# Attention product with the probabilities as loaded weights, in a gated cross-attention layer

**Profiler page.** The page is one execution under the profiler, slowest core; times in us unless marked ns, Lnnn a source line. Parts: engine busy times, 40 slices in busy tenths (PEclk is TensorE's granted clock), DMA queues, the critical chain, the costliest instruction groups (busy, mean ns, idle before and its releaser), DMA issues.

```text
span 1113.4 us, 27947 instructions
## 1 busy us (share of the span) xinstructions
PE 1009.8 (91%) x10466; PEld 896.9 (81%) x10466; DVE 733.0 (66%) x1446; ACT 564.2 (51%) x1000; POOL 564.2 (51%) x588
## 2 busy tenths in 40 slices
PE   2157999999999999999999999999999999999977
PEld 2026788898888888888888888888888888888866
DVE  1157766676777766676777766677777676766732
ACT  2013555555556555555555555565565555555443
POOL 2005455555655555555555555556555565655422
PEclk9587999999999999999999999999999999999998
DMA  8711111101111111111111111111111111100000
GB/s 160 165 45 60 36 43 50 47 32 54 52 42 52 52 38 52 44 32 52 45 49 52 52 38 52 33 42 52 42 52 52 51 39 54 35 25 12 11 29 10
DMA packets 56703, 53.72 MB, mean 48 GB/s; under 512 B 4962, under 2 KB 56274, under 8 KB 56658
## 3 DMA queue, kind: packets, MB, share of 16 engines
q1 hardware_dynamic: 55522, 52.04, 16.1%
q10 hardware_dynamic: 1136, 1.05, 0.3%
HBM read 42.56 MB, written 10.52 MB: 48 GB/s over the span
## 4 chain that ended last, share of the span: by engine, by line
PE 80%; DVE 8%; ACT 4%; SPq 3%; issue 2%; DMA 1%; POOL 1%; DVEq 0%; POOLq 0%; ACTq 0%
PE y L1146 17%; PE i L1122 16%; PE s L1050 9%; PE i L1134 4%; PE i L963 4%; PE y L963 4%; PE s L1034 4%; PE i L973 4%; PE y L982 3%; PE y L973 3%; PE y L1098 3%; PE o L1063 3%; PE s L1027 2%; PE o L1072 2%; DVE XT_lo L723 2%
## 5 line engine op out<-in xcount | busy, mean ns | idle before, releaser
L441 POOL TENSOR_TENSOR T<-T,top 128x512 f32<-128x512 f32 x256 | 263.7, 1041 | 175.2 <-DVE top L707 175.2
L448 POOL TENSOR_TENSOR H_lo<-hf,H_hi 128x512 fp32r<-128x512 f32 x128 | 165.1, 1290 | 142.6 <-ACT H_hi L587 142.6
L698 DVE SCALAR_TENSOR_TENSOR T<-s,rstd,bias 128x512 f32<-128x512 f32 x256 | 187.1, 742 | 5.1 <-PE s L1034 3.3
L707 DVE TENSOR_REDUCE top<-T 128x4 f32<-128x512 f32 x256 | 171.1, 680 | 3.1
L1050 PE MATMUL s<-ident,T 128*128 128x128 f32 x1024 | 153.9, 279 | 10.8 <-POOL T L441 10.8
L533 ACT ACTIVATE PT<-s 128x512 f32<-128x512 f32 x256 | 149.7, 600 | 25.9 <-PE s L1050 25.9
L778 DVE SCALAR_TENSOR_TENSOR hf<-r,val,i 128x512 f32<-128x512 f32 x128 | 95.4, 745 | 89.1 <-ACT i L578 89.1
L1146 PE MATMUL y<-wf_hi,H_lo 128*128 128x256 f32 x512 | 152.6, 298 | 1.5 <-POOL H_lo L448 1.5
L1122 PE MATMUL i<-XT_lo,wi_hi 128*128 128x256 f32 x512 | 146.4, 286 | 0.3
L1122 PE MATMUL i<-XT_hi,wi_lo 128*128 128x256 f32 x512 | 143.6, 280 | 0.0
L1122 PE MATMUL i<-XT_hi,wi_hi 128*128 128x256 f32 x512 | 143.6, 280 | 0.0
(11 more groups left out here) (138 smaller groups left out, 2344.7 us busy)
## 6 DMA issues: line engine op xcount, KB each, us to landing
CT<-ctx_t SPq DMA_DIRECT2D x32, 256.0 KB, 2.8
XL<-x_t SPq DMA_DIRECT2D x32, 256.0 KB, 3.1
XS<-x SPq DMA_DIRECT2D x32, 256.0 KB, 3.0
X<-x SPq DMA_DIRECT2D x32, 256.0 KB, 3.4
out<-X SPq DMA_DIRECT2D x32, 256.0 KB, 2.2
MB<-mask_scratch SPq DMA_DIRECT2D x32, 128.0 KB, 3.1
bias_scratch<-bias_row SPq DMA_DIRECT2D x1, 2048.0 KB, 24.7
ffn_stage<-wi_t ACTq DMA_DIRECT2D x1, 1024.0 KB, 5.1
```

The costliest lines, as they stand in the source:

```text
L441: nc.gpsimd.tensor_tensor(T[:, b, j, :, :], T[:, b, j, :, :], top[:, b, j, :].unsqueeze(2).broadcast_to([P, 4, SEQ]), ALU.subtract).then_i ...
L448: nc.gpsimd.tensor_tensor(HS[1][:, 2 * n:2 * n + 2, :], hf[:, n % 2, :].rearrange("p (f t) -> p f t", f=2), HS[0][:, 2 * n:2 * n + 2, :].b ...
L698: nc.vector.scalar_tensor_tensor(out=T[:, b, j, :, :].rearrange("p i k -> p (i k)"), in0=s_bank[j][:, :], scalar=rstd1[:, par, b:b + 1], i ...
L707: nc.vector.tensor_reduce(top[:, b, j, :], T[:, b, j, :, :], AX_X, ALU.max).then_inc(top_done, 1)
```

**Timings so far.**

| | before |
|---|---|
| time, median of 3 (us) | 1115.6 (1114.15 to 1115.76) |
| the profiled execution: time, span (us) | 1115.17, 1113.4 |
| TensorE busy | 1009.8 us, 91%, 10466 matmul records |
| TensorE weight loads busy | 896.9 us, 81% |
| VectorE, ScalarE, GpSimd busy | 733.0, 564.2, 564.2 us |
| mean granted clock of TensorE | 0.972 |

**Task.**

```python
q = (dst @ Wq.T).reshape(B, T_q, H, D_K)          # dst = layernorm(x)
k = (src @ Wk.T).reshape(B, T_k, H, D_K)
v = (src @ Wv.T).reshape(B, T_k, H, D_K)
scores = jnp.einsum('bqhd,bkhd->bhqk', q, k) + bias[None]
scores = jnp.where(mask, scores, -1000000000.0)
attn = jax.nn.softmax(scores, axis=-1)
out = jnp.einsum('bhqk,bkhd->bqhd', attn, v).reshape(B, T_q, H * D_K)
return out @ Wo.T
...
x = x + jnp.tanh(g_xattn[0]) * xattn(ctx_1024, _layernorm(x), mask, ...)
x = x + jnp.tanh(g_ffn[0]) * ffn(_layernorm(x), ...)   # 256 -> 1024 -> 256, two low-rank experts
```

**Modification.** The operands of `attend` change places. The block of `PT` of a head (128 keys by 128 queries) becomes the loaded weight, and 17 columns of `V` of that head (16 values and one column of ones) are streamed. The result has queries on partitions and lies where `normalise` reads it, so the copy to `OE` on ScalarE, the four transposes on TensorE and their two semaphores go, and `normalise` waits for `attend` itself.

```diff
@@ vector: normalise
-                dve.wait_ge(tok_done, 2 * g + b + 1)
+                dve.wait_ge(av_done, 8 * g + 4 * b + 4)
                 by_head = o_bank[:, :].rearrange("p (h e) -> p h e", e=2 * DK)
@@ tensor: attend
                 for i in range(4):
                     head = 8 * (i // 2) + 2 * j + i % 2
-                    last = nc.tensor.matmul(o_bank[32 * i:32 * i + 32, j * SEQ:(j + 1) * SEQ],
-                                            V[:, par, b, head, :], PT[:, j, i * SEQ:(i + 1) * SEQ],
-                                            start=True, stop=True)
+                    at = (4 * j + i) * 2 * DK
+                    last = nc.tensor.matmul(o_bank[:, at:at + DK + 1], PT[:, j, i * SEQ:(i + 1) * SEQ],
+                                            V[:, par, b, head, 0:DK + 1], start=True, stop=True)
                 last.then_inc(av_done, 1)
-
-            def attended_by_token(group, b):
-                g, par, half = group
-                pe.wait_ge(oe_done, 2 * g + b + 1)
-                for j in range(NBANK):
-                    last = nc.tensor.transpose(o_bank[:, j * SEQ:(j + 1) * SEQ], OE[:, j * SEQ:(j + 1) * SEQ],
-                                               ident[:, :])
-                last.then_inc(tok_done, 1)
@@ tensor: step
                     transpose_scores(near[-2], 1, 3)
-                    attended_by_token(near[-2], 0)
...
-                if near[-2]:
-                    attended_by_token(near[-2], 1)
@@ scalar
-            def attended(group, b):
-                g, par, half = group
-                act.wait_ge(av_done, 8 * g + 4 * b + 4)
-                if from_group(2 * g + b, 1):
-                    act.wait_ge(tok_done, 2 * g + b)
-                act.activation(OE[:, :], o_bank[:, :], ACT.Copy).then_inc(oe_done, 1)
@@ scalar: step
-                if near[-2]:
-                    attended(near[-2], 1)
...
                     exps(near[-1], 1, 0)
-                    attended(near[-1], 0)
                     exps(near[-1], 1, 1)
```

More of the change, by code:

```diff
@@ L143, in flamingo_layer @@
         PT = sb("PT", [P, NBANK, 512])
-        OE = sb("OE", [P, 512])
         recip = sb("recip", [P, H])
@@ L236, in flamingo_layer @@
         av_done = sem("av_done")
-        oe_done = sem("oe_done")
-        tok_done = sem("tok_done")
         recip_done = sem("recip_done")
@@ L1304 @@
     result = run(nc, [arrays], core_ids=[0])
-    return result.results[0][_OUT]
+    return np.ascontiguousarray(result.results[0][_OUT])
```

**After the run.** Change in run time: +8.4%.

The changed kernel takes 1209.2 us (median, 1207.5 to 1211.9) beside 1115.7 us before: ratio 1.0837, 95% interval 1.0813 to 1.086, or +93.5 us. The profiled execution has a span of 1207.3 us. TensorE is busy 1133.3 us (94%) with 10210 matmul records, its weight loads 1093.0 us (91%), ScalarE 532.9 us; the mean granted clock is 0.929, where it was 0.972.

What follows compares the result with a forecast made beforehand. TensorE was taken to bound the kernel, busy 388.61 of 400 us. 205 - 55 - 27 = +123 us, less at most about 20 us for gaps, became +105 us expected: 1220 us, 8 in 10 between 1172 and 1262.

Steps and rivals of the forecast that it cites:

- Each record would cost about 0.10 us: Changed attends: each of 2048 records loads a whole 128x128 block, the load sets the pace; 0.10 us each, 205 us.
- The attends before cost 55 us: Attends before the change: eight overlapping matmul records, 0.21 us an attend, 256 attends at 55 us.
- The transposes give back 27 us: Four transposes removed per sequence on TensorE: about 0.11 us each, 0.43 us together, 27 us for 64 sequences.
- the longer attends fill gaps of TensorE of at most 20 us: Part of the longer attends falls where TensorE waited for ScalarE or VectorE; gives back at most about 20 us.
- the 30.6 us that the prediction named: Steady part of the kernel before: a group of two sequences takes about 30.6 us.
- The clock was taken as 1.00 throughout: Steady part read at a granted clock of 1.00; load cost scaled to full clock; no clock term in the sum.
- Strongest way to end not slower: Full loads 48 ns each, 98 us for 2048, 16 us more than removed, absorbed: 1113 us; faster 0.04, same 0.02.

**Why the prediction came near in its total and missed three of its terms.**

The main cause, outright: with the probabilities as the loaded operand, each of the 2048 matmul records of the attends loads a 128x128 block and costs 0.106 us however little is streamed. Per step of the loop the attends take 6.89 us, where they took 2.99. Less what the missing transposes and the shorter waits give back, this makes the kernel 53.8 us slower: with the same loads, but up to 128 columns streamed behind each so that the clock holds, it took 1169.7 us, against 1115.9 us of the kernel before in the same comparison. The other 39.5 us, from 1169.7 to 1209.2, come from TensorE's clock, which falls to half in most steps when only 17 columns are streamed behind the same loads.

1. *Each record would cost about 0.10 us, 205 us in all, taken from a start-up product at half clock.* Right: 0.106 us at full clock, 217 us in all. Sixteen records take 1.70 us with 17 columns and with 128, and with half as many loads (probabilities and `V` in float32r, one record per head) a record still took 0.11 us, and the kernel 1119.2 us, 90 us less than the changed one. The Trainium skill, page "TensorE: Matmul & The Clock Gate", section "LDWEIGHTS (loading the stationary operand)", gives a load as its number of columns over 1.2, in ns; for 128 columns that is 107 ns, an estimate from the page. This trace agrees, with 0.106 us at a granted clock of 1.00.

2. *The attends before cost 55 us, from the spread of eight starts.* This step failed: the term was too low by 40 us, which made the forecast too high. From the start times of one step before, the five blocks of attends take 2.99 us from their first record to the first record of the next block; in 32 steps that is 95 us. A block of 8 records takes 0.36 us to the next start and one of 16 takes 0.58, so eight further records do cost only 0.22 us; but the rest of a block's 0.36 us and the waits behind the blocks come on top, and the spread of the starts holds neither.

3. *The transposes give back 27 us, and the longer attends fill gaps of TensorE of at most 20 us.* The 27 us are the right price of the transposes, 0.88 us per step; the second half of the step failed, since it took the idle share for all the free time: 388.6 us busy of 400 seemed to leave 11, and even that comes to 27 us over the 960 us of the steady part. A record's duration of about 0.28 us runs over into the gap behind it, so short waits do not show as idle time. With the copy and the transposes alone taken out of the kernel before, which leaves the product unturned, it was only 8 us faster for 28 us of work, and waits for VectorE took their place. In the other direction the longer attends cover such waits. Of one full-clock step before and one with up to 128 columns streamed behind the 128x128 loads (the wide streams), from start times of records:

| us per step | before | wide streams | difference |
|---|---|---|---|
| attends | 2.99 | 6.89 | +3.90 |
| transposes of the product | 0.88 | 0 | -0.88 |
| everything else, waits included | 27.63 | 26.22 | -1.41 |
| step | 31.50 | 33.11 | +1.61 |

Everything else is the same 254 records in both, and takes 1.41 us less: about 45 us in 32 steps, where the prediction had at most 20. (A step takes 31.3 to 31.5 us before, not the 30.6 us that the prediction named; none of its terms hangs on that.) The timeline of the kernel before shows two waits in one step, behind the attends; the bracket is the idle time that shows, and what ended it:

```profile
659.03 0.27 PE L973 MATMUL y<-wo_hi,O_hi 128*128 128x256 f32 x1
659.23 0.64 PE L1063 MATMUL o<-PT,V 128*32 128x128 f32 x16
660.17 0.66 PE L982 MATMUL y<-ident,X 128*128 128x128 f32 x4 [0.30 <-DVE X L761]
660.76 0.64 PE L1063 MATMUL o<-PT,V 128*32 128x128 f32 x16
661.34 0.66 PE L1050 MATMUL s<-ident,T 128*128 128x128 f32 x4
662.32 0.39 PE L1098 MATMUL y<-XT_lo,la_hi 128*128 128x256 f32 x1 [0.33 <-DVE XT_lo L723]
```

The same place with wide streams; the same two products follow without a bracket:

```profile
659.79 0.28 PE L960 MATMUL y<-wo_hi,O_hi 128*128 128x256 f32 x1
659.91 1.95 PE L1052 MATMUL o<-V,PT 128*128 128x128 f32 x16
661.69 0.60 PE L969 MATMUL y<-ident,X 128*128 128x128 f32 x4
662.13 1.87 PE L1052 MATMUL o<-V,PT 128*128 128x128 f32 x16
663.83 0.64 PE L1037 MATMUL s<-ident,T 128*128 128x128 f32 x4
664.22 0.37 PE L1079 MATMUL y<-XT_lo,la_hi 128*128 128x256 f32 x1
```

From the four transposes to the product behind them it is 662.32 - 661.34 = 0.98 us in the kernel before and 664.22 - 663.83 = 0.39 us here; the difference of 0.59 us is waiting for `XT_lo`, of which the bracket shows only 0.33 us. Not all of the 1.41 us is waiting, though. The record ahead of a block of attends takes 0.20 us to the next start before (659.03 to 659.23) and 0.12 us here (659.79 to 659.91); four such places make 0.36 us per step, no wait shows at them, and their cause stays open. The remaining 0.5 us or so lies in small differences at other places, and how much of it is waiting is not shown. A wait stands in the row of the attends as well: the 16 records ahead of the product of `X` take 0.94 us, the other blocks of 16 take 0.58.

4. *The clock was taken as 1.00 throughout.* The loss of clock was missing from the sum. In the changed kernel the mean granted clock is 0.929 instead of 0.972, and 92 us of the steady part run at half. Streaming up to 128 columns behind the same loads held it at 1.00 through the steady part and took 1169.7 us: at half clock were 171 us of the whole span in the changed kernel and 71 us in that one, and the 100 us between them cost 39.5 us. About 33 us of these lie between the first products of `inner` of the first and the last group (1046.1 us against 1013.0) and 6 us in the start-up, where that product of the first group starts at 140.8 us against 134.7 (128.5 before) and the clock differs too: 0.70 against 0.93 between 100 and 125 us. With the same instructions as in the changed kernel and two attends of each step issued later, out of the dense stretch, the time at half clock in the steady part fell from 92 to 21 us, but a wait of 1.05 us per step for VectorE opened, and the time was 1216.8 us.

5. *Strongest way to end not slower: full loads issued as densely as those of 32 columns, 48 ns each.* It did not happen; the loads are 0.106 us apart.

That the total came out near (+105 us forecast, +93.5 measured) is luck, since two errors have opposite signs: 54 us without the loss of clock where 105 were expected, and a loss of clock of 39.5 us where none was. Of the 51 us that the first is short, about 40 lie in the attends before and 25 in the waits and the other small differences; the longer attends, 6.89 us per step or 220 us where 205 were expected, took 15 back.

**What to carry to other kernels.**

When operands of a product change places, count loads first: here a float32 record with a 128x128 load cost 0.106 us with 17 streamed columns and with 128, so a swap that streams 17 columns pays for the load anyway. A busy share of 97% on an engine with overlapping records does not tell how much time is free; sum the spacing of starts per step, and look at each place where the spacing exceeds the pace. And look at the granted clock after every change that thins out TensorE's streams: here more streamed columns at the same number of loads made the kernel 39.5 us faster.

**What the runs showed of the hardware that was not expected.**

- The clock fell with no gap in TensorE's records. In the stretch shown, its records were 0.11 us apart and its busy time complete, and the granted clock went from 1.00 to 0.50 (2.4 to 1.2 GHz) amid products with 17 streamed columns. With the same loads and up to 128 columns streamed behind them no such fall came in the steady part. The Trainium skill, page "TensorE: Matmul & The Clock Gate", section "HAM oscillation — how this bites in real kernels", describes falls behind waits of TensorE for a DMA; here it was thin streams without a wait, and the measurement decides.
- A load of float32r, 128x128, costs the same as one of float32: eight records in 0.90 us, 0.11 us each, at 18 columns. The Trainium skill, page "TensorE: Matmul & The Clock Gate", section "Weight-path perf modes — Fast Weight Load (FWL) and DoubleRow", tells of a mode, switched on by the compiler, in which full loads of types other than FP32 are about twice as fast; no such gain shows here for float32r.
- In the kernel before, 32-column loads in four column strips let eight records start within 0.16 us, and eight further ones add only 0.22 us, 0.027 us each. Records that stream 256 columns start 0.117 us apart in the same trace, so eight streams of 128 columns one after the other would take about 0.47 us (an estimate from that row): the strips work side by side, and this is what the change gave up. A record with a 128x128 load and as many streamed columns cost 0.106 us, four times as much; how much of that is the wider load and how much the lost strips, no run separates.
